# The second feed-forward moved into the second attention's block, in plain fp32, and the first sequence's gating spread over rounds

## The edit

The second feed-forward no longer has a block of its own. Its weights are loaded in the rounds, from unit 40 on, into space of the attention's query and output weights that are used up. The LoRA product is made at steps 247 to 253, the sum of squares at step 259, and tiles 0 to 3 are transposed and multiplied at steps 259 to 271, between the last contexts and out-projections; tiles 4 to 7 follow. The products are plain fp32, one matmul for each pair, without a high and low part of input and weight. Gating and adding of the first sequence take one tile a step, its statistics follow one every four steps, and the first matmul into each out-projection bank waits for that bank's tile only. The last sequence's gating is interleaved with its statistics in pairs of tiles.

```diff
--- before.py
+++ after.py
...
+            def wq_part(n, k=1):
+                return wq_all[:, :, :, :].rearrange("p h c n -> p (h c n)")[:, n * D:(n + k) * D]
+            w_raw = wq_part(0, KC).rearrange("p (k n) -> p k n", k=KC)
+            fa, fb, mag = wq_part(KC)[0:R1, :], wq_part(KC + 1)[0:R1, :], wq_part(KC + 2)
+            w_sq = wq_part(7, KC).rearrange("p (k n) -> p k n", k=KC)
+            norm, ones = wq_part(11), wq_part(12)[:, 0:P]
+            WQ_FREE, WB_FREE = HP + 13, HP + 12
+            w_eff, factor, f_x = wb_all[:, 0:KC, :], wb_all[:, 4:6, :], wb_all[:, 6:8, :]
+            f_h = wb_all[:, 8:10, :].rearrange("p s (k n) -> p s k n", k=KC)
+            y_g = wb_all[:, 10:12, :]
...
+            BA_AT = {247: 0, 249: 1, 251: 2, 253: 3}
+            XT_AT = {259: 0, 263: 1, 267: 2, 271: 3}
+            Y_AT = {263: (0,), 267: (1,), 271: (2, 3)}
+            n_bank, y_bank = s_bank[0], (s_bank[1], s_bank[0])
...
+                        k = u - 40
+                        if 0 <= k < KC:
+                            sp.wait_ge(wlo_done, HP + k + 1)
+                            sp.dma_start(w_raw[:, k, :], a["wf1"][k * P:(k + 1) * P, :]).then_inc(w_in, 16)
+                        if k == KC:
+                            sp.wait_ge(wlo_done, HP + 7)
+                            sp.dma_start(fa, a["fa1"]).then_inc(w_in, 16)
+                            sp.dma_start(fb, a["fb1"]).then_inc(w_in, 16)
+                            sp.dma_start(mag, bc(a["mag1"], [P, D])).then_inc(w_in, 16)
+                    for t in range(TILES):
+                        sp.wait_ge(x4_done, t + 1)
+                        sp.dma_start(out_dram[:, t, :], x[:, t, :]).then_inc(stored, 16)
+                    sp.wait_ge(stored, 16 * TILES)
...
                             pe.wait_ge(clo_done, j + 1)
                             pe.wait_ge(blo_done, j + 1)
-                            if p == 0:
-                                ge(pe, x3_done, TPB * b)
                         for n in tiles:
+                            if p == 0 and b > 0:
+                                pe.wait_ge(x3_done, TPB * (b - 1) + n + 1)
...
+                    def lora(k):
+                        if k == 0:
+                            pe.wait_ge(qrot, 2 * UNITS)
+                            pe.wait_ge(w_in, 16 * (KC + 3))
+                        else:
+                            pe.wait_ge(weff_done, k)
+                        pe.matmul(q_bank[:, :], fa[:, k * P:(k + 1) * P], fb, start=True, stop=True).then_inc(ba_ps, 1)
+                    def sum_squares():
+                        pe.wait_ge(ones_set, 1)
+                        pe.wait_ge(wsq_done, KC)
+                        pe.wait_ge(exp_done, ROUNDS - 1)
+                        for k in range(KC):
+                            mm = pe.matmul(n_bank[:, :], ones, w_sq[:, k, :], start=(k == 0), stop=(k == KC - 1))
+                        mm.then_inc(norm_ps, 1)
+                    def tile_T(t):
+                        pe.wait_ge(f_xn, t + 1)
+                        if t == 0:
+                            pe.wait_ge(weff_done, KC)
+                        else:
+                            pe.wait_ge(f_hf, t)
+                        for c in range(KC):
+                            mm = pe.transpose(q_bank[:, c * P:(c + 1) * P], f_x[:, t % 2, c * P:(c + 1) * P], ident[:, :])
+                        mm.then_inc(f_xT, 1)
+                    def tile_y(t):
+                        pe.wait_ge(f_hf, t + 1)
+                        if t == 0:
+                            pe.wait_ge(exp_done, ROUNDS)
+                        elif t == 1:
+                            pe.wait_ge(norm_done, 1)
+                        else:
+                            pe.wait_ge(yg_done, t - 1)
+                        for c in range(KC):
+                            mm = pe.matmul(y_bank[t % 2][:, :], f_h[:, t % 2, c, :], w_eff[:, c, :],
+                                           start=(c == 0), stop=(c == KC - 1))
+                        mm.then_inc(y_ps, 1)
...
+                        if s in BA_AT:
+                            lora(BA_AT[s])
+                        if s == ROUNDS + 3:
+                            sum_squares()
+                        if s in XT_AT:
+                            tile_T(XT_AT[s])
+                        for t in Y_AT.get(s, ()):
+                            tile_y(t)
+                    tile_T(TPB)
+                    for t in range(TPB, TILES):
+                        if t + 1 < TILES:
+                            tile_T(t + 1)
+                        tile_y(t)
...
-                    def evict(b):
-                        for n in range(TPB):
-                            dve.wait_ge(o_ps, 2 * HP * (b + 1) - 1 + n // 2)
-                            dve.tensor_tensor(o_bank[n][:, :], o_bank[n][:, :], gate[:, 0, b, :], ALU.mult).then_inc(og_done, 1)
-                        for n in range(TPB):
-                            i = TPB * b + n
-                            dve.wait_ge(og_done, i + 1)
-                            dve.tensor_tensor(x[:, i, :], o_bank[n][:, :], x[:, i, :], ALU.add).then_inc(x3_done, 1)
-                    def stats_of(b):
-                        for t in range(TPB * b, TPB * (b + 1)):
-                            dve.wait_ge(x3_done, t + 1)
-                            tile_stats(dve, t)
+                    def gated(b, n):
+                        dve.wait_ge(o_ps, 2 * HP * (b + 1) - 1 + n // 2)
+                        dve.tensor_tensor(o_bank[n][:, :], o_bank[n][:, :], gate[:, 0, b, :], ALU.mult).then_inc(og_done, 1)
+                    def added(b, n):
+                        i = TPB * b + n
+                        dve.wait_ge(og_done, i + 1)
+                        dve.tensor_tensor(x[:, i, :], o_bank[n][:, :], x[:, i, :], ALU.add).then_inc(x3_done, 1)
+                    def w_sum(k):
+                        if k == 0:
+                            dve.wait_ge(blo_done, WB_FREE)
+                        dve.wait_ge(ba_ps, k + 1)
+                        dve.tensor_tensor(w_eff[:, k, :], q_bank[:, :], w_raw[:, k, :], ALU.add).then_inc(weff_done, 1)
+                    def variance(t):
+                        dve.wait_ge(stat_done, 3 * TILES + t + 1)
+                        dve.bn_aggr(mv[:, t, :], stats[:, t, :]).then_inc(f_var, 1)
+                    def tile_rstd(t0, t1):
+                        dve.wait_ge(f_std, t1)
+                        dve.reciprocal(rstd[:, t0:t1], rstd[:, t0:t1]).then_inc(f_rstd, t1 - t0)
+                    def tile_xn(t):
+                        dve.wait_ge(f_rstd, t + 1)
+                        if t >= 2:
+                            dve.wait_ge(f_xT, t - 1)
+                        dve.tensor_scalar(f_x[:, t % 2, :], x[:, t, :], mv[:, t, 0:1], rstd[:, t:t + 1],
+                                          ALU.subtract, ALU.mult).then_inc(f_xn, 1)
+                    def factors():
+                        link = Chain(dve, factor_chain)
+                        dve.wait_ge(norm_done, 1)
+                        link(dve.reciprocal(norm, norm))
+                        link(dve.tensor_tensor(norm, norm, mag, ALU.mult))
+                        for b in range(B):
+                            link(dve.tensor_tensor(factor[:, b, :], norm, gate[:, 1, b, :], ALU.mult))
+                    def tile_gate(t):
+                        dve.wait_ge(y_ps, t + 1)
+                        if t >= 2:
+                            dve.wait_ge(x4_done, t - 1)
+                        dve.tensor_tensor(y_g[:, t % 2, :], y_bank[t % 2][:, :], factor[:, t // TPB, :],
+                                          ALU.mult).then_inc(yg_done, 1)
+                    def stats_of(t):
+                        dve.wait_ge(x3_done, t + 1)
+                        tile_stats(dve, t)
...
-                        for b in range(B):
-                            if s == 8 * (HP * (b + 1) + 2):
-                                evict(b)
-                                stats_of(b)
+                        if s - 1 in BA_AT:
+                            w_sum(BA_AT[s - 1])
+                        if s == ROUNDS + 2:
+                            tile_rstd(0, TPB)
+                            tile_xn(0)
+                            tile_xn(1)
+                        if s == ROUNDS + 4:
+                            factors()
+                        if s == ROUNDS + 7:
+                            tile_xn(2)
+                            tile_gate(0)
+                        if s == ROUNDS + 11:
+                            tile_xn(3)
+                            tile_gate(1)
+                        n = s - 8 * (HP + 2)
+                        if 1 <= n <= TPB:
+                            added(0, n - 1)
+                        if 0 <= n < TPB:
+                            gated(0, n)
+                        if n in (11, 15, 19, 23):
+                            stats_of(n // TPB - 2)
```

(112 more changed lines are left out.)

## What the kernel has to compute

```python
x = L0_attn_hidden_states
...
sa, ca, ga, sb, cb, gb = (mod[:, 0], mod[:, 1], mod[:, 2], mod[:, 3], mod[:, 4], mod[:, 5])
...
h = _layernorm(x, axis=-1) * (1 + ca) + sa
x = x + ga * _L1_attn_ref(h, ...)
h = _layernorm(x, axis=-1) * (1 + cb) + sb
x = x + gb * _L1_ffn_ref(h, L1_ffn_W, L1_ffn_lora_A, L1_ffn_lora_B, L1_ffn_magnitude)

def _L1_ffn_ref(x, W, lora_A, lora_B, magnitude):
    base = jnp.einsum('bsi,oi->bso', x, W)
    lora = jnp.einsum('bsr,or->bso', jnp.einsum('bsi,ri->bsr', x, lora_A), lora_B)
    eff_W = W + lora_B @ lora_A
    column_norm = jax.lax.stop_gradient(jnp.sqrt(jnp.sum(eff_W * eff_W, axis=1)))
    result = (base + lora) / column_norm[None, None, :]
    return result * magnitude[None, None, :]
```

## Where the time went without the edit

| | us |
| --- | --- |
| median of 3 runs (959.36 to 962.72) | 961.4 |
| the profiled execution's own time | 959.71 |
| its span | 957.8 |
| VectorE gates, adds and takes statistics of tiles 4 to 7 (886.19 to 893.65) | 2.70 + 2.47 + 2.46 |
| the last block's first weight load issued / its LoRA product begins, at | 893.93 / 900.84 |
| its four LoRA matmuls (half clock: 0.51 in 900 to 914) | 7.19 |
| busy share of TensorE, VectorE, ScalarE, GpSimd over the span | 86%, 72%, 57%, 56% |

### Profiler output for the unedited kernel

One profiled execution on the slowest core, in us unless ns is written; L12 is line 12 of the kernel. 1 busy time (PEld: TensorE's weight loads), 2 busy tenths in 40 slices (PEclk: granted clock), 3 DMA queues, 4 the chain that ended last, 5 costly groups with the idle time before them and its releaser, 6 DMA issues. The chain is left out here.

```text
span 957.8 us, 15142 instructions
## 1 busy us (share of the span) xinstructions
PE 827.3 (86%) x4592; PEld 551.7 (58%) x4592; DVE 687.3 (72%) x1331; ACT 542.9 (57%) x1167; POOL 536.4 (56%) x480
## 2 busy tenths in 40 slices
PE   3699994699996976899999999997999999997476
PEld 1478873577774853466565656564565565654144
DVE  3648887645343645989888989898889898883553
ACT  3667883633323844766666666664666666662233
POOL 1415342011222226989888888895898888872013
PEclk9989997799997987999999999998999999999589
DMA  8350000844422621666666666664666666664101
GB/s 332 120 206 2 1 2 2 225 118 154 142 79 83 193 67 28 167 159 152 153 154 151 155 152 150 156 155 100 148 158 151 155 152 153 152 153 118 60 22 67
DMA packets 91521, 120.86 MB, mean 126 GB/s; under 512 B 30320, under 2 KB 41584, under 8 KB 91440
## 3 DMA queue, kind: packets, MB, share of 16 engines
q1 hardware_dynamic: 66864, 86.31, 32.4%
q10 hardware_dynamic: 24576, 33.59, 14.3%
HBM read 42.22 MB, written 2.10 MB: 46 GB/s over the span
## 5 line engine op out<-in xcount | busy, mean ns | idle before, releaser
L1451 DVE TENSOR_REDUCE nmax<-bank 128x1 f32<-128x512 f32 x256 | 174.1, 680 | 46.6 <-PE bank L1394 44.5
L1527 ACT ACTIVATE prob<-bank,nmax 128x512 f32<-128x512 f32 x172 | 118.4, 688 | 110.6 <-DVE nmax L1451 99.8
L1588 POOL TENSOR_TENSOR prob<-prob,rinv 128x512 f32<-128x512 f32 x129 | 132.6, 1042 | 36.8 <-DVE rinv L1459 34.7
L1392 PE MATMUL bank<-xk_hi,q_hi 128*128 128x512 f32 x256 | 113.1, 442 | 23.4 <-ACT prob L1527 16.2
L1467 DVE STREAM_TRANSPOSE blk<-prob 128x512 f32<-128x512 f32 x172 | 120.2, 699 | 7.3 <-ACT prob L1542 5.8
L1392 PEld LDWEIGHTS bank<-xk_hi,q_hi 128*128 128x128 f32 x256 | 48.3, 189 | 101.2 <-issue 51.8
L1393 PE MATMUL bank<-xk_lo,q_hi 128*128 128x512 f32 x256 | 101.7, 397 | 0.0
L1394 PE MATMUL bank<-xk_hi,q_lo 128*128 128x512 f32 x256 | 100.8, 394 | 0.0
L1583 POOL TENSOR_TENSOR q_lo<-stage_a,q_hi 128x512 fp32r<-128x512 f32 x64 | 82.2, 1285 | 28.3 <-ACT q_hi L1521 28.2
L1579 POOL TENSOR_TENSOR stage_a<-stage_a 128x512 f32<-128x512 f32 x64 | 82.9, 1295 | 7.1 <-DMA stage_a<-stage_a 6.2
L1527 ACT ACTIVATE stage_a<-bank,nmax 128x512 f32<-128x512 f32 x84 | 57.8, 689 | 45.7 <-DVE nmax L1451 39.3
(11 more groups left out here) (240 smaller groups left out, 1980.7 us busy)
## 6 DMA issues: line engine op xcount, KB each, us to landing
pT<-blk SPq DMA_DIRECT2D x256, 64.0 KB, 2.0
pT<-blk ACTq DMA_DIRECT2D x256, 64.0 KB, 2.1
raw_e<-blk SPq DMA_DIRECT2D x256, 64.0 KB, 2.1
raw_e<-blk ACTq DMA_DIRECT2D x256, 64.0 KB, 2.1
raw_e<-in_wo SPq DMA_DIRECT2D x16, 512.0 KB, 3.9
stage_a<-stage_a SPq DMA_DIRECT2D x128, 64.0 KB, 2.0
raw_e<-in_wmod SPq DMA_DIRECT2D x6, 1024.0 KB, 11.1
stage_a<-in_wmod SPq DMA_DIRECT2D x12, 512.0 KB, 4.4
```

Of the source, the lines that this page charges most:

```text
L1392: pe.matmul(sbk, q_hi[:, u % 2, q], xk_hi[:, 2, ks], start=True, stop=False)
L1451: dve.tensor_reduce(nmax[:, s % RING:s % RING + 1], s_bank[s % 2][:, :], AX.X, ALU.max, negate=True).then_inc(max_done, 1)
L1527: act.activation(prob[s % RING], s_bank[s % 2][:, :], ACT.Exp, bias=nmax[:, s % RING:s % RING + 1], accum_out=rsum[:, s % RING:s % RING + ...
L1588: pool.tensor_tensor(prob[s % RING], prob[s % RING], bc(rinv[:, s % RING:s % RING + 1], [P, S]), ALU.mult).then_inc(norm_pool, 1)
```

## Measured

Run time went down by 3.4%.

The changed kernel takes 928.62 us (median of 4 runs, 926.43 to 932.12) against 961.1 us (four runs of the kernel before, 959.36 to 962.72); the ratio is 0.9663, with a 95% interval of 0.9642 to 0.9683. In a second set of runs it took 925.7 us against 961.74, ratio 0.9628 (0.961 to 0.9645). The profiled execution took 926.43 us, its span is 924.3 us.

The account below looks back on a forecast made before the run. TensorE bounds the attention; afterwards the kernel waits. Drain to 894.5, then 12, 15.5, 5.4 and 2 give 929.4; LoRA adds 3.4, spreading saves 4.5: span 928.3, median 3.6 above, about 931 us, range 922 to 943.

Parts of the forecast that it names:

- Its last addition: End of the forecast: span 928.3 us against 957.8, median time 3.6 above the span, so about 931.
- Inside the attention TensorE is the limit, after the rounds it is not: Attention: TensorE busy 98.27 of 100 us at clock 1.00; from 867.65 to 957.8 us the kernel mostly waits in turn.
- The drain, up to half the last out-projection: New tail from 867.65 to 894.5 us: contexts, norm sums, out-projections, transposes, two tile products, waits about 3.
- Tile 4's product "12 us later": After the drain, VectorE gates, adds, takes statistics and normalises, so tile 4's product starts about 12 us later.
- Four tiles in 15.5 us: Tiles 4 to 7 at 3.4 + 0.6 us each, less one transpose, make 15.5 us.
- The end after the last product: Kernel's end: the stretch after the last tile product stays about 5.4 us.
- With 2 for half clock after the remaining wait: Tail: 2 us added for half clock after the remaining wait, giving an end at 929.4 us.
- The LoRA product "adds 3.4": In the TensorE-bound rounds, the LoRA product moved there adds 3.4 us.
- The spread gating "4.5 saved": Rounds: spreading removes most of TensorE's 6.26 us gap and the half-clock matmuls after it; VectorE 88% busy; 4.5 us saved.
- The plain form "dearer on TensorE, but no hi/lo chain": Tile products: four plain fp32 matmuls 3.4 us at full clock against 2.8 for twelve split ones, without the hi/lo chain.
- The strongest way to the other side: Tail stays interrupted, all new plain fp32 work (34 us at full clock) runs at half clock, ending at 965 us; slower 0.02.

## Afterwards

### Why the prediction was right, and which terms were off

The prediction said 931 us, 922 to 943; the kernel takes 928.6, and 925.7 in a second set of runs. Its last addition, a span of 928.3 and 3.6 for the median above it, comes to 931.9 and not to 931. The changed kernel's span was 924.3, 4.0 below the sum, and its median stands 4.3 above that span.

The main cause of the gain is that TensorE no longer stands idle behind the rounds: from the first context of the drain to the end the kernel takes 55.9 us instead of 90.2, with TensorE idle for 7.3 us instead of 33.7, busy for 48.7 instead of 57.3, and its clock at 1.00 instead of 0.81. The first sequence's tiles, multiplied while VectorE works on the second, are the largest part that a run shows. With the first sequence's four tiles taken out of the drain and put behind the second sequence's statistics and the second sequence's gating in one burst again the changed kernel took 940.3 us, 12 to 15 more; TensorE then waited 7.71 us for a normalised tile, and that stretch of the kernel was 12.7 us longer. With the early weight loads alone the kernel before took 951.1 us instead of 961.1. With the first sequence's gating spread alone it took 956.3 instead of 961.7; with that burst put back into the changed kernel it took 931.2, 2.6 or 5.5 us more than without. With the plain fp32 products alone the kernel before took 959.9 against 961.1, which is within the noise. Some 4 us of the 33.5 by which the spans differ (33.5 - 12.7 - 9.9 - 5.5 - 1.1 = 4.3) are left over for taking the LoRA product and norm sums (7.19 + 6.58 us before) out of the last block, less what they cost in the rounds; that part was not run by itself. The remainder is rough: it mixes medians with spans, the early loads alone are uncertain by 3 us either way, and the parts need not add up.

Step by step:

- "Inside the attention TensorE is the limit, after the rounds it is not": right. Inside, it was 98.27 of 100 us busy before, and still 96.69 after the change; behind the rounds, before the change, idle for more than a third of the time.
- The drain, up to half the last out-projection, was forecast at 26.9 us (867.65 to 894.5). It took 25.2 (868.40 to 893.6). The terms hold: two contexts 7.3 us, norm sums 3.70 against 3.4, each tile product 3.60 against 3.4. The waits were 1.38 us at one place and little else, against 3 forecast.
- Tile 4's product "12 us later": it came 11.5 later, at 905.06. VectorE does the second sequence's work in the meantime, and tiles 2 and 3 fill 7.03 us of it.
- Four tiles in 15.5 us: 14.8 (905.06 to 919.84), with 3.87 a tile as against the 4.0 summed. The end after the last product was 4.5, not 5.4; the kernel before had 5.2 (952.62 to 957.8).
- "With 2 for half clock after the remaining wait": missed, it is 0. The wait was 1.69 us and the clock stayed at 1.00; with the tiles taken out it was 0.66 after 7.71 us without work. By the Trainium skill, "TensorE: Matmul & The Clock Gate", section "What's actually happening", the throttled state is the default and activity releases it. The trace agrees in that the clock stayed at 1.00 from 868 us on, where TensorE was kept at work. The length of one wait does not tell it: inside the rounds of the same kernel half clock followed a wait of 1.43 us.
- The LoRA product "adds 3.4": too small, the rounds that carry it took 5.4 us more (25.2 instead of 19.8). Four matmuls take 4.2 us of TensorE; the fourth waited 1.94 us for VectorE's sum of the one before, and behind that wait the clock was 0.66 for 5 us. The sum had only TensorE's own time, worked out as for a tile product. From the low part of the last couple of heads before that product to the first context of the drain the kernels with it took 25.1 to 27.0 us, those without it 19.4 to 20.0.
- The spread gating "4.5 saved": the mechanism is right, the size 5.5 when it is done alone (956.28 against 961.74). VectorE does the same work at 98% busy there (19.65 of 20 us), but TensorE waits 1.42 us at the longest instead of 6.26.
- The loads in the rounds were given no price. In the kernel that had only them the couples of heads fell 0.9 us behind those of the kernel before. Other pairs of kernels with and without the loads give 0.2 and 1.6, so the size is open.
- The plain form "dearer on TensorE, but no hi/lo chain": right in direction, 3.87 us a tile instead of 4.17. As a gain of its own it is not resolved (1.1 us, within the noise). With the form alone, the product at low clock gives most of it back: it takes 5.1 us, where the split one took 3.9.

That the time came out so near is partly luck, for the misses partly cancel: 5.9 us too much were allowed after the rounds, and 2.9 too little inside them (2.0 of LoRA, 0.9 if the loads cost that), and 1.0 us too little was expected of the spreading; -5.9 + 2.9 - 1.0 is the 4.0 by which the span came out below the 928.3 of the sum. The strongest way to the other side, all new fp32 work at half clock, did not come about: the tail ran at clock 1.00. Even with the tiles taken out and TensorE idle for 7.71 us only the first tile's product, 5.07 us, and the transposes around it were slow; the other seven products ran at full clock.

### What to carry to other kernels

Where a stage ends in a long chain on other engines, look for independent work of the next stage that TensorE can do in it; here half of the next stage was ready, and putting it there, with the gating in pairs, was worth 12.7 us, while its plain form alone was worth nothing that the runs resolve. Ask of every wait that is removed what the clock did after it: loads moved early let the next product start 6.7 us sooner and saved 8 us by the spans, 10 by the medians. When small matmuls are slipped into a saturated loop, price their round trip through the other engines, not only their own time.

### What the runs showed of the hardware

The clock also falls after short waits, and not alike in each execution. TensorE's timeline of the changed kernel, some 10 us after the first sequence's gating began:

```profile
654.38 0.80 PE L1438 MATMUL bank<-xk_hi,q_hi 128*128 128x512 f32 x1 [1.43 <-ACT stage_a L1715]
```

The same place in another execution of the same kernel:

```profile
654.50 0.50 PE L1438 MATMUL bank<-xk_hi,q_hi 128*128 128x512 f32 x1 [1.42 <-ACT stage_a L1715]
655.81 0.80 PE L1465 MATMUL bank<-b_hi,cT_hi 128*128 128x512 f32 x1 [0.35 <-DVE cT_lo L1643]
```

After nearly the same wait the first is at half clock at once, the second only after three more matmuls and a wait of 0.35 us; the kernel with the spreading alone, with a wait of 1.42 us there, kept 1.00 through these 20 us. So a stretch of short waits may or may not cost clock, and this may be part of the 926.43 to 932.12 us that one kernel's runs spread over; that was not tested.
